# Thirty-two zero-padded rows for the three small matmuls that round the scores and add the row terms

**Profile.** The page is one execution under the profiler, slowest core; times in us unless marked ns, Lnnn a source line. Parts: engine busy times, 40 slices in busy tenths (PEclk is TensorE's granted clock), DMA queues, the critical chain, the costliest instruction groups (busy, mean ns, idle before and its releaser), DMA issues. The chain is left out here.

```text
span 5809.9 us, 83052 instructions
## 1 busy us (share of the span) xinstructions
PE 3826.1 (66%) x28179; PEld 2892.2 (50%) x28179; DVE 3616.9 (62%) x4921; ACT 1640.2 (28%) x1966; POOL 1100.2 (19%) x748
## 2 busy tenths in 40 slices
PE   1454456111112774999841741899899999999998
PEld 1232233000001553666610321677688998889898
DVE  5665665899997995333368776677744444444433
ACT  0211222111112994666575210111111111111111
POOL 0000000111112440000000000000045555555554
PEclk9666667555555555555565555899899999999999
DMA  8777674644541221222253540222222323232321
GB/s 245 216 207 228 201 212 147 147 116 122 121 111 45 90 90 43 99 99 96 97 176 83 176 115 1 59 65 62 65 53 43 56 43 56 43 55 43 55 43 26
DMA packets 406124, 588.34 MB, mean 101 GB/s; under 512 B 111484, under 2 KB 336040, under 8 KB 393448
## 3 DMA queue, kind: packets, MB, share of 16 engines
q1 hardware_dynamic: 252008, 481.49, 29.4%
q0 software_dynamic: 102400, 47.31, 5.7%
q10 hardware_dynamic: 51584, 57.61, 3.4%
HBM read 391.92 MB, written 193.78 MB: 101 GB/s over the span
## 5 line engine op out<-in xcount | busy, mean ns | idle before, releaser
L2207 DVE TENSOR_TENSOR ex_h<-ex_u_ps,ex_g 128x456 f32<-128x456 f32 x384 | 242.7, 632 | 605.6 <-ACT ex_g L2168 605.6
L2168 ACT ACTIVATE ex_g<-ex_g_ps 128x456 f32<-128x456 f32 x384 | 211.3, 550 | 1276.2 <-PE ex_u_ps L1771 1276.2
L2081 POOL DMA_INDIRECT out_dram<-ex_o,idx x256 | 471.5, 1842 | 464.2 <-DVE ex_o L2216 405.7
L610 PE MATMUL s_ps<-kb,qb 16*114 16x228 bf16 x1536 | 121.6, 413 | 654.9 <-DVE absmax L630 626.5
L2146 PE MATMUL ex_o_ps<-we_d,ex_h 128*114 128x192 f32 x3072 | 515.6, 328 | 34.9 <-DVE ex_h L2207 34.9
L2146 PEld LDWEIGHTS ex_o_ps<-we_d,ex_h 128*114 128x114 f32 x3072 | 495.9, 178 | 49.7 <-DVE ex_h L2207 43.9
L349 PE MATMUL qv_ps<-xt,w_in_f 96*96 96x456 f32 x512 | 290.3, 731 | 262.9 <-ACT qk L434 234.1
L610 PEld LDWEIGHTS s_ps<-kb,qb 16*114 16x114 bf16 x1536 | 52.4, 189 | 724.1 <-DVE absmax L630 695.4
L1075 ACT ACTIVATE cx_a<-cx_s_ps,scalars 114x1368 int16<-114x1368 f32 x256 | 356.7, 1400 | 188.0 <-PE cx_s_ps L1029 187.0
L629 DVE TENSOR_REDUCE rowmax<-s_ps 114x1824 f32 x192 | 392.5, 2044 | 14.9 <-PE s_ps L610 14.9
L630 DVE TENSOR_REDUCE absmax<-s_ps 114x1824 f32 x192 | 392.5, 2044 | 0.0
(11 more groups left out here) (299 smaller groups left out, 8048.7 us busy)
## 6 DMA issues: line engine op xcount, KB each, us to landing
patch_in<-in_patches_dram SPq DMA_DIRECT2D x112, 1344.0 KB, 11.0
qk_columns<-qk ACTq DMA_DIRECT2D x32, 684.0 KB, 4.2
qf<-qk_columns SPq DMA_DIRECT2D x256, 85.5 KB, 3.6
kf<-qk_columns SPq DMA_DIRECT2D x256, 85.5 KB, 3.8
context_t<-cx_out SPq DMA_DIRECT2D x32, 684.0 KB, 3.4
mo_c<-context_t SPq DMA_DIRECT2D x32, 684.0 KB, 4.0
h_tokens<-h ACTq DMA_DIRECT2D x32, 342.0 KB
x_columns<-xt ACTq DMA_DIRECT2D x32, 342.0 KB, 22.7
```

Of the source, the lines that this page charges most:

```text
L2081: nc.gpsimd.indirect_dma_start(out=out_d, out_offset=bass.IndirectOffsetOnAxis(ap=idx[x][:, q * CH + j:q * CH + j + 1], axis=0), in_=o[k % ...
```

**Starting point.**

| what | us |
|---|---|
| median of 3 runs | 5800.76 |
| the profiled execution's own time | 5811.77 |
| its span in the profile | 5809.9 |
| TensorE busy | 3826.1 (66%) |
| VectorE busy | 3616.9 (62%) |
| ScalarE busy | 1640.2 (28%) |
| GpSimd busy | 1100.2 (19%) |
| mean granted TensorE clock | 0.721 of full speed |

**Reference program.**

```python
def fake_quant(x, bits=BITS):
    qmax = float(2 ** (bits - 1) - 1)
    scale = jnp.maximum(jnp.max(jnp.abs(x)), 1e-08) / qmax
    q = jnp.clip(jnp.round(x / scale), -qmax, qmax) * scale
    return x + jax.lax.stop_gradient(q - x)
...
q = fake_quant(to_heads(q))
k = fake_quant(to_heads(k))
v = fake_quant(to_heads(v))
scores = jnp.einsum('bhqd,bhkd->bhqk', q, k) / jnp.sqrt(jnp.float32(Dh))
scores = fake_quant(scores)
attn = fake_quant(jax.nn.softmax(scores, -1))
ctx = jnp.einsum('bhqk,bhkd->bhqd', attn, v)
```

**Modification.** The three small matmuls take all 32 rows of their strip in place of 2, 1 and 5, in both stages. For that the constant operands and the unused rows of the row-term buffer are set to zero, and the constants are written into their own rows of each strip, one strip at a time.

```diff
 def head_constants(v, step, unround, aux):
-    v.memset(step[:], 1.0)
-    v.memset(unround[:], -4096.0)
-    for s in range(2):
-        v.memset(aux[s][:], 12288.0)
+    for t in (step, unround, *aux):
+        v.memset(t[:], 0.0)
+    v.drain()
+    for j in range(4):
+        v.memset(step[32 * j:32 * j + 2], 1.0)
+        v.memset(unround[32 * j:32 * j + 1], -4096.0)
+        for t in aux:
+            v.memset(t[32 * j:32 * j + 1], 12288.0)
     v.drain()
     for j in range(4):
         ins = v.memset(step[32 * j:32 * j + 1], 4096.0)
...
-pe.matmul(out[j], aux[s][32 * j:32 * j + 2, c, a:a + HALF], step[32 * j:32 * j + 2],
+pe.matmul(out[j], aux[s][32 * j:32 * j + 32, c, a:a + HALF], step[32 * j:32 * j + 32],
           start=False, stop=False)
...
-mm = pe.matmul(out[j], aux[s][32 * j:32 * j + 1, c, a:a + HALF],
-               unround[32 * j:32 * j + 1], start=False, stop=True)
+mm = pe.matmul(out[j], aux[s][32 * j:32 * j + 32, c, a:a + HALF],
+               unround[32 * j:32 * j + 32], start=False, stop=True)
...
-pe.matmul(out[b], step[32 * j:32 * j + 2, 0:HALF], aux[s][32 * j:32 * j + 2, c, q],
+pe.matmul(out[b], step[32 * j:32 * j + 32, 0:HALF], aux[s][32 * j:32 * j + 32, c, q],
           start=False, stop=False)
...
-pe.matmul(out[b], unround[32 * j:32 * j + 1, 0:HALF], aux[s][32 * j:32 * j + 1, c, q],
+pe.matmul(out[b], unround[32 * j:32 * j + 32, 0:HALF], aux[s][32 * j:32 * j + 32, c, q],
           start=False, stop=False)
...
-mm = pe.matmul(out[b], terms[32 * j:32 * j + 5, 0:HALF], aux[s][32 * j:32 * j + 5, c, q],
+mm = pe.matmul(out[b], terms[32 * j:32 * j + 32, 0:HALF], aux[s][32 * j:32 * j + 32, c, q],
                start=False, stop=True)
...
-v.memset(terms[:], 1.0)
+v.memset(terms[:], 0.0)
+v.drain()
+for j in range(4):
+    v.memset(terms[32 * j:32 * j + 5], 1.0)
```

**Estimate beforehand.** It took TensorE to bound the context stage (busy 564 of 590 us, clock 0.50) and VectorE the row-sum stage; 5801 us plus 25 for fills minus 130 from a higher clock gave about 5696 us, range 5655 to 5830.

**Effect.** New time over old: 1.0049, so close to no change.

The changed kernel took 5838.32 us (median of 12 runs, 5825.00 to 5856.28), and the kernel before took 5809.72 us beside it (median of 12 runs, 5789.86 to 5832.43). The ratio is 1.0049, with a 95% interval of 1.0034 to 1.0065: slower by half a per cent, about 28 us. The profiled execution of the changed kernel took 5852.12 us, its span 5850.4 us.

A forecast was written before the change was run, and what follows sets the result against it.

The forecast's parts named there:

- The price of the fills: Before the first loads of the row-sum and context stages: extra constant fills cost 12 and 13 us, 25 us in all.
- The step that failed: Context stage: strips of 32 rows raise TensorE's clock from 0.50 for most of the stage, saving about 130 us.
- the forecast's 50 of 188 us: Context stage: with the clock raised, ScalarE becomes the bound and some 50 of its 188 us idle time stay.
- The premise: Context stage at 0.50, expert and shared matmuls of 96 and 128 rows at 0.98, similarly busy: working rows differ.
- The other points: A matmul of 32 rows takes as long as one of 2; the row-sum stage, VectorE busy 372 of 381 us, gains nothing.
- The rival named beforehand: Context stage: clock follows busy time, not rows, stays at 0.50, nothing saved, 5826 us; slower had chance 0.25.

**Why the prediction was wrong.**

**The main cause** of the loss is the fills of the constants. The changed kernel writes the row-term constant into single rows, eight fills of 1.20 us in each of two stages, and the first loads of the stage wait for them; the clock, which was to pay for this, did not move. Put into the kernel before by themselves, these fills raised the time from 5799.29 to 5823.48 us, a ratio of 1.0039 (1.0025 to 1.0053), out of the 1.0049 (1.0034 to 1.0065) that the whole change measured; in the traces the first loads wait 12.2 and 13.5 us longer, 25.6 us of a difference of about 28 us. With the matmuls of 32 rows kept and the buffers filled whole again, the kernel took 5811.83 us, 12.5 us above 5799.29 (ratio 1.0004 to 1.0042), and the stretch from the first fill to the last exponential was 3.8 us longer than before, in place of 26.9 us. The few microseconds that remain, 28 against 25.6 and 12.5 against the 5.6 by which the first loads wait longer in that last run, lie within the intervals of the ratios and are not explained.

**The price of the fills was right.** The forecast priced eight more fills of a row at 1.20 us and eight short ones at 0.31 us in each stage, 12 and 13 us, 25 us in all; the traces show 12.2 and 13.5 us. That it fits so closely is in part luck. It left out the gap of 0.23 us ahead of the long fills; it also priced a short one at 0.31 us, where it took 0.25 us, and took the zeroing of the two buffers to cost what their old fills did, 1.20 us each, where both together took 1.35 us, and these nearly cancelled.

**The step that failed is the clock.** The forecast said: "With the change the three heads of a group fill three strips of 32 rows all the time, so I expect the clock to rise there for most of the stage", which was to save 130 us. The clock stayed at 0.50 throughout the context stage, and ScalarE's wait for the score matmuls was 187.6 us after the change and 187.0 us before. Nor do strips of 32 rows work all the time: of the 2.2 us of a group some 0.5 us go to the products with the values, whose weights are 114 rows deep and 32 columns wide. How much of ScalarE's wait a raised clock would have left (the forecast's 50 of 188 us, an estimate, which makes 138 and not 130) was not tested, since it never rose. The Trainium skill, "TensorE: Matmul & The Clock Gate", section "What's actually happening", lets the clock follow how busy the engine has been of late. The traces agree with that only in part: with more small matmuls of 32 rows the clock did fall at pauses of TensorE, but at about 95% busy it stood at 0.50 here, and with as many of 1 to 5 rows at 0.50 through 112 us without a pause.

**The premise held, the conclusion did not.** It was inferred from two stages, one with mostly few rows at 0.50 and one with 96 and 128 rows at 0.98, that rows decide. Rows do count: with two extra trios (a trio is three matmuls, one for each head of a group) ahead of each small one, in one execution each, the context stage stayed at 0.50 throughout and took 1212 us where they had 1 to 5 rows, and had a mean clock of 0.73 and took 923 us where they had 32. But the comparison said nothing of how much is enough. Three strips of 32 rows side by side were taken for nearly as good as a matmul of 96 or 128 rows. With the small matmuls 128 rows deep the clock did rise, to 1.00 within the first 21 us, and stayed there. With the extra trios of 32 rows, more columns than the kernel has work for, it rose as early, but fell at 14 pauses of about 6 us, which the run with 128 rows does not have. The changed kernel's own stretches of 32 rows never raised it. Of either the kernel gains nothing: the extra columns made the stage 723 and 923 us long, where it takes 589 us at half the clock.

**Zeros were not the reason.** The matmuls of 128 rows, which raised the clock, had mostly zero weights, and with real data in place of the zeros, in two of the three small products (which leaves out the rounding of the scores), the clock stayed at 0.50 and the stage at 589 us.

**The other points held.** A matmul of 32 rows takes what one of 2 takes: the median is 391 ns with 2 rows and 391 ns with 32. The row-sum stage gave nothing, as forecast: VectorE's sum took 376.3 us before and after.

**The rival named beforehand came true in its outcome**, a clock that stays at 0.50 and 25 us lost, 5826 us; counted from the 5809.72 us that the kernel before took beside the changed one, its 25 us make 5835, against 5838.32 measured. Its ground, that the clock goes by busy time and rows do not matter, did not hold.

**What keeps the clock down in the changed kernel stays open.** It differs in three ways from the run with extra trios of 32 rows: its streams of scores are shorter; the narrow products with the values take a larger share (0.5 us of each 2.2 us, against 0.5 of 4.5 us at the same clock); and TensorE's pauses in it are short, 0.6 to 1.0 us, but come about every 19 us. No run told these apart. The pauses alone do not look sufficient: with the extra trios the clock came back within 13 us of unbroken work after 5 of its 14 falls, and the changed kernel has 31 unbroken stretches of 13 us and more in which it never rose.

**What to carry to other kernels.**

A fill of one partition cost as much here as a fill of all 128 (1.20 us), so constants for single rows are dear where the first load of a stage waits for them; if the other operand of the product is zero in the unused rows, the whole buffer can be filled with any finite value. A difference between two stages in one trace can show what matters, and still not how much of it is needed: before a gain is booked on a higher clock, look for a stage of the same shape that has it. And ask what a raised clock costs: here every form that raised it streamed so many more columns that the stage became longer than it is at half the clock.

**What the runs showed of the hardware.**

- TensorE's granted clock depended on the rows at work. With the same matmuls in number and width, the context stage stood at 0.50 (1.2 GHz) for 1212 us with 1 to 5 rows in the small ones, and went up and down between 0.50 and 1.00 (2.4 GHz) with 32. With small matmuls of 128 rows, which do not run side by side, so that as many columns follow each other, it stayed at 1.00 after the first 21 us. But 32 rows at 95% busy did not suffice everywhere: the changed kernel's stage stood at 0.50 for 589 us.
- The fall came within a pause and the return at very different times after it. With the extra trios of 32 rows the clock fell at each of 14 pauses of about 6 us (in one, TensorE was busy 0.40 of 4.00 us), and it came back after 8 to 71 us of unbroken work. With as many matmuls of 1 to 5 rows it did not rise in 71 to 112 us of unbroken work.
- The time of a fill goes by the elements of one partition: 1368 bf16 elements took 1.20 us over 128 partitions and 1.20 us over one, and two zero fills of the same bytes as 684 uint32 elements took 1.35 us together. This agrees with the Trainium skill, "VectorE: DVE Perf Modes", section "Zero memsets can be issued as uint32 (trn2)", by which a fill takes a cycle per element whatever the type.
